# Token embedding: position rows added by TensorE, evictions on ScalarE, low halves of the pixels on VectorE

## The edit

VectorE no longer evicts: `by_act(g)` is `GI` for every group, so ScalarE evicts all four images of a group with a scale only, and TensorE first writes the position rows into the bank, as an identity product of fp16 high and low parts, 384 columns wide. VectorE makes the low halves of the pixels; GpSimd keeps two small operations a group. The 18-row product has 128 rows, with weights that are zero outside the group's 18 (`w_of`). The token buffers `h` are three, not two. The chain has eight parts, one with each of groups 0 to 7, and the taps are made with groups 8 to 13 (`KG` = 8). The first fold and the first `low_rows` come ahead of the loop, and the identity is loaded at the start.

```diff
+XG = C * GT
+EARLY, FEW = NG, 2
+NH = 3
+def by_act(g):
+    return GI if g < EARLY else FEW
...
-        KG, NK = 5, NCG // GI
+        KG, NK = 8, NCG // GI
...
@@ scalar
+            def evict(g):
+                i = g % NH
+                if g >= NH:
+                    act.wait_ge(s[f"h_out{i}"], 32 * (g // NH))
+                    act.wait_ge(s["u_ready"], g - NH + 1)
+                    act.wait_ge(s["stats_ready"], g - NH + 1)
+                for m in range(GI - by_act(g), GI):
+                    act.wait_ge(s["tokens_ready"], GI * g + m + 1)
+                    nc.scalar.mul(h[i][:, m].rearrange("p k d -> p (k d)"), ps[0:HALF, GI * (g % 2) + m, 0:2 * D],
+                                  1.0 / SCALE).then_inc(s["h_act"], 1)
...
+            rest_high(0)
+            act.wait_ge(s["w_ready"], 1)
+            for j in range(QG):
+                last = nc.scalar.mul(w_of[:, j], w_x[:], signs[:, 2 + j:3 + j])
             for step in range(NG + 3):
-                if step < NG and step % QG == 0:
+                if 0 < step < NG and step % QG == 0:
                     rest_high(step // QG)
                 if step < NG:
                     split(step)
+                if 0 <= step - 3 < NG:
+                    normal(step - 3)
+                if 0 <= step - 1 < NG:
+                    evict(step - 1)
                 if 0 <= step - 2 < NG:
                     store(step - 2)
-                if 0 <= step - 3 < NG:
-                    normal(step - 3)
                 if 0 <= step - 2 - KG < NK:
                     taps_out_of(step - 2 - KG)
@@ gpsimd
-            def low(g):
-                for c in range(C):
-                    n = C * g + c
-                    pool.wait_ge(s["xh_ready"], n + 1)
-                    nc.gpsimd.tensor_tensor(xl[g % 2][:, c], xa[n % NSLOT][:], xh[g % 2][:, c],
-                                            ALU.subtract).then_inc(s["xl_ready"], 1)
...
@@ tensor
+                    first = m < GI - by_act(g)
+                    if not first:
+                        for part in (add_h, add_l):
+                            nc.tensor.matmul(ps[0:HALF, bank, 0:2 * D], ident[0:HALF, 0:HALF], part[:], start=(part is add_h),
+                                             stop=False, skip_group_check=True)
                     for k in range(2):
...
-                        last = nc.tensor.matmul(out, es[g // QG % 2][p, t], w_x[p], start=False, stop=True)
+                        last = nc.tensor.matmul(out, es[g // QG % 2][:, t], w_of[:, j], start=False, stop=True,
+                                                skip_group_check=True)
@@ vector
+            def low(g):
+                for c in range(C):
+                    n = C * g + c
+                    dve.wait_ge(s["xh_ready"], n + 1)
+                    nc.vector.tensor_tensor(xl[g % 2][:, c], xa[n % NSLOT][:], xh[g % 2][:, c],
+                                            ALU.subtract).then_inc(s["xl_ready"], 1)
...
+                nc.vector.tensor_scalar(nm[i][:], mv[i][:, :, 0:1], -1.0, None, ALU.mult)
+                nc.vector.tensor_scalar(ve[i][:], mv[i][:, :, 1:2], EPS, None, ALU.add).then_inc(s["ve_ready"], 1)
...
+            fold(0)
             dve.wait_ge(s["whi_ready"], 1)
...
+            low_rows(0)
...
             for at in range(NG + 2):
-                if at < NG:
+                if 0 < at < NG:
                     fold(at)
                     if at % QG == 0:
                         low_rows(at // QG)
                 if 0 <= at - 2:
                     finish(at - 2)
+                if at < NG:
+                    low(at)
                 chain(at)
```

More of the change, by code:

```diff
@@ L154, in pieces_of, with evictions, all_evictions @@
     return views
+def by_act(g):
+    return GI if g < EARLY else FEW
+def evictions(g, m):
+    a = sum(by_act(n) for n in range(g))
+    if m >= GI - by_act(g):
+        return "h_act", a + m - (GI - by_act(g)) + 1
+    return "h_dve", GI * g - a + m + 1
+def all_evictions(g):
+    a = sum(by_act(n) for n in range(g + 1))
+    return (("h_act", a), ("h_dve", GI * (g + 1) - a))
 def toeplitz_slots(area):
@@ L194, in embed @@
         w_x = sb("w_x", [ROWS, D], F16)
-        signs = sb("signs", [ROWS, 2])
+        w_of = sb("w_of", [ROWS, QG, D], F16)
+        signs = sb("signs", [ROWS, 2 + QG])
         kf = sb("kf", [CG * KA, NCG, CG * KB])
@@ L208, in embed @@
         xe = [sb(f"xe{i}", [ROWS, GT]) for i in range(2)]
[L209 to L213, removed]
+        half = spare[:, 0:4 * XG // 2].bitcast(F16)
+        xh, xl = ([half[:, i * XG:(i + 1) * XG].rearrange("p (c t) -> p c t", c=C) for i in n] for n in ((0, 1), (2, 3)))
+        eh = sb("eh", [ROWS, GT], F16)
+        esb = sb("esb", [ROWS, 2, GT], F16)
+        es = [esb[:, i] for i in range(2)]
+        add_h = sb("add_h", [HALF, 2 * D], F16)
+        add_l = sb("add_l", [HALF, 2 * D], F16)
         add = sb("add", [HALF, 2, D])
         pos = sb("pos", [HALF, 2, D])
-        at = 4 * C * GT // 2 + 4 * GT // 2
+        at = 4 * XG // 2
         size = GI * 2 * D
         h = [spare[0:HALF, at + i * size:at + (i + 1) * size].rearrange("p (m k d) -> p m k d", m=GI, k=2)
-             for i in range(2)]
+             for i in range(NH)]
         st = sb("st", [HALF, GI * 2, 6])
-        mv = [sb(f"mv{i}", [HALF, GI * 2, 2]) for i in range(2)]
+        mv = [sb(f"e_mv{i}", [HALF, GI * 2, 2]) for i in range(NH)]
         mhalf = sb("mhalf", [HALF, GI * 2, 1])
[L223 to L228, removed]
+        ve = [sb(f"e_ve{i}", [HALF, GI * 2, 1]) for i in range(NH)]
+        nm = [sb(f"e_nm{i}", [HALF, GI * 2, 1]) for i in range(NH)]
+        rs = [sb(f"e_rs{i}", [HALF, GI * 2, 1]) for i in range(NH)]
+        nb = [sb(f"e_nb{i}", [HALF, GI * 2, 1]) for i in range(NH)]
+        ident = consts["ident"]
         ps = ctx.enter_context(nc.psum_tensor("ps", [128, 2 * GI, 512], F32))
@@ L233, in embed @@
         names = ("loaded_w", "loaded_a", "loaded_c", "pos_in", "pws_ready", "wps_ready", "whi_ready", "w_ready",
-                 "hc_ready", "cmv_ready", "cve_ready", "crs_ready", "uc_ready", "vector_done", "powers_ready",
+                 "cmv_ready", "cve_ready", "crs_ready", "uc_ready", "vector_done", "powers_ready",
                  "kf_ready", "zero_ready", "taps_out", "k0_in", "yc_ready", "out_done",
-                 "add_ready", "folded", "xh_ready", "xl_ready", "eh_ready", "es_ready", "tokens_ready",
-                 "h_ready", "stats_ready", "mv_ready", "ve_ready", "rs_ready", "mr_ready", "nb_ready", "const_ready",
-                 "u_ready", "h_out0", "h_out1")
+                 "folded", "xh_ready", "xl_ready", "eh_ready", "es_ready", "tokens_ready",
+                 "h_act", "h_dve", "stats_ready", "mv_ready", "ve_ready", "rs_ready", "nb_ready", "const_ready",
+                 "u_ready", "h_out0", "h_out1", "h_out2")
         s = {name: sem(name) for name in names}
@@ L307, in _ @@
             act.dma_start(signs[:], io["signs"][:]).then_inc(s["loaded_c"], 16)
+            act.dma_start(ident[:], io["ident"][:]).then_inc(s["loaded_c"], 16)
             act.dma_start(add[:], io["pos"][0]).then_inc(s["pos_in"], 16)
@@ L320, in rest_high @@
                 act.wait_ge(e_in[m % 2], 16 * (m // 2 + 1))
-                nc.scalar.copy(eh[m % 2][:], xe[m % 2][:]).then_inc(s["eh_ready"], 1)
+                if m >= 1:
+                    act.wait_ge(s["es_ready"], m)
+                nc.scalar.copy(eh[:], xe[m % 2][:]).then_inc(s["eh_ready"], 1)
+            def evict(g):
[8 more added lines that the diff above has]
+                                  1.0 / SCALE).then_inc(s["h_act"], 1)
             def store(g):
-                act.wait_ge(s["h_ready"], GI * (g + 1))
+                for name, count in all_evictions(g):
+                    if count:
+                        act.wait_ge(s[name], count)
                 rows = resid.rearrange("(b l) d -> b l d", l=SEQ)[GI * g:GI * (g + 1), 1:SEQ]
@@ L327, in store @@
                     act.dma_start(rows[:, k * HALF:(k + 1) * HALF].rearrange("b l d -> l b d"),
-                                  h[g % 2][:, :, k]).then_inc(s[f"h_out{g % 2}"], 16)
+                                  h[g % NH][:, :, k]).then_inc(s[f"h_out{g % NH}"], 16)
             def normal(g):
@@ L336, in normal @@
                 for n in range(2 * GI):
-                    last = nc.scalar.activation(u[0:HALF, n % 2, GI * g + n // 2], h[g % 2][:, n // 2, n % 2],
-                                                ACT.Identity, bias=nb[g % 2][:, n], scale=rs[g % 2][:, n])
+                    last = nc.scalar.activation(u[0:HALF, n % 2, GI * g + n // 2], h[g % NH][:, n // 2, n % 2],
+                                                ACT.Identity, bias=nb[g % NH][:, n], scale=rs[g % NH][:, n])
                 last.then_inc(s["u_ready"], 1)
             def taps_out_of(r):
-                act.wait_ge(s["h_ready"], GI * (KG + r + 1))
+                for name, count in all_evictions(KG + r):
```

(125 more changed lines are left out.)

## The program it belongs to

```python
def tok(x, freq_weight_h, freq_weight_w, proj_w, proj_b, cls_token, pos):   # x: 64 x 3 x 224 x 224
    xf = rfft2(patches_16x16(x), norm='ortho').real * freq_weight_h[:, None] * freq_weight_w
    out = concatenate([cls, xf.reshape(B, 196, -1) @ proj_w.T + proj_b], 1) + pos
h = tok(...)                                        # 64 x 197 x 192
h = h + attn(layernorm(h), A_re, A_im, B, C, delta) # K = sum_n coef * exp(dA * l); causal convolution of 197 taps
h = h + ffn(layernorm(h), ...)                      # 8 experts, top 2, and a shared expert
```

## The kernel as it stood

| | |
|---|---|
| time, median of 3 runs | 1261.13 us (1257.78 to 1263.29) |
| profiled execution: time, span | 1271.13 us, 1269.3 us |
| TensorE, VectorE, ScalarE, GpSimd busy, whole span | 84%, 74%, 46%, 58% |
| first token product; last one | 34.71 us; 249.65 us |
| TensorE waiting for the low halves (L370), whole block | 50.1 us |
| VectorE in the chain's five parts | 29.2 to 44.1, 46.8 to 59.7, 67.2 to 79.3, 86.7 to 99.0, 108.8 to 118.1 us |
| VectorE in one group, around 80 us | folds 2.75, evictions 1.95, statistics 2.18 and 0.64 us |
| three folds (L568), around 177 us | 5.01 us |
| start to start of two 128x98 by 128x192 products | 0.16 us at 150 us, 0.08 us at 160 us |
| one group of TensorE, taps among it | 16.9 us from 128 to 158 us, then 11.07 us |
| granted clock: 125 to 155 us, 165 to 245 us | 0.50, 1.00 |
| statistics of the last group, its normalising | 250.56 to 253.4 us, 256.03 to 259.6 us |

### Its profile

One profiled execution on the slowest core, in us unless ns is written; L12 is line 12 of the kernel. 1 busy time (PEld: TensorE's weight loads), 2 busy tenths in 40 slices (PEclk: granted clock), 3 DMA queues, 4 the chain that ended last, 5 costly groups with the idle time before them and its releaser, 6 DMA issues. The chain is left out here.

```text
span 1269.3 us, 27635 instructions
## 1 busy us (share of the span) xinstructions
PE 1068.1 (84%) x8823; PEld 737.7 (58%) x8824; DVE 937.6 (74%) x2719; ACT 587.7 (46%) x1091; POOL 735.7 (58%) x762
## 2 busy tenths in 40 slices
PE   2764999877357799999999999699999999993997
PEld 2553777676334466666666666456666666661665
DVE  6999689822254888878878886568888888881888
ACT  1123456532243566555555554145555555551332
POOL 1346678600025677877777786237777777774553
PEclk9977599978779899999999999899999999995999
DMA  6453778897898636323433321634444444433997
GB/s 217 152 191 128 267 240 284 216 248 145 155 206 203 162 102 161 98 79 97 108 91 96 99 71 55 191 92 128 119 128 130 127 125 127 140 108 94 317 311 235
DMA packets 213274, 198.10 MB, mean 156 GB/s; under 512 B 69728, under 2 KB 192130, under 8 KB 212926
## 3 DMA queue, kind: packets, MB, share of 16 engines
q1 hardware_dynamic: 179048, 144.88, 41.3%
q0 software_dynamic: 19488, 39.17, 9.0%
q10 hardware_dynamic: 14646, 12.87, 4.5%
HBM read 123.58 MB, written 74.41 MB: 156 GB/s over the span
## 5 line engine op out<-in xcount | busy, mean ns | idle before, releaser
L1630 POOL DMA_INDIRECT parts<-unit_yu,unit_token x208 | 215.6, 1036 | 74.3 <-issue 74.0
L1193 POOL DMA_INDIRECT routed<-rows_w,slot x198 | 213.9, 1080 | 68.3 <-issue 68.1
L448 PE MATMUL ps<-w_hi,spare 128*98 128x192 f16 x384 | 110.1, 287 | 50.1 <-POOL spare L370 50.1
L1043 PE MATMUL pso<-ffn_w_hi,hh 128*128 128x192 f16 x480 | 119.2, 248 | 33.9 <-DVE hl L1379 30.1
L370 POOL TENSOR_TENSOR spare<-area,spare 128x784 f16<-128x784 f32 x48 | 89.7, 1895 | 85.2 <-ACT spare L317 85.2
L1374 DVE SCALAR_TENSOR_TENSOR hf<-psu,sg 128x512 f32<-128x512 f32 x120 | 82.8, 690 | 70.7 <-PE psu L1028 43.9
L1116 ACT ACTIVATE sg<-psg 128x512 f32<-128x512 f32 x120 | 71.8, 599 | 125.7 <-PE psg L1028 125.7
L1043 PE MATMUL pso<-ffn_w_hi,hl 128*128 128x192 f16 x480 | 119.0, 248 | 0.0
L1043 PE MATMUL pso<-ffn_w_lo,hh 128*128 128x192 f16 x480 | 119.0, 248 | 0.0
L1028 PE MATMUL psg<-xt,ffn_w_hi 128*128 128x512 f16 x360 | 118.9, 385 | 0.0
L1028 PE MATMUL psu<-xt,ffn_w_hi 128*128 128x512 f16 x360 | 118.6, 384 | 0.0
(11 more groups left out here) (246 smaller groups left out, 3174.5 us busy)
## 6 DMA issues: line engine op xcount, KB each, us to landing
unit_xu<-routed SPq DMA_DIRECT2D x53, 392.0 KB
area<-in_xa_dram SPq DMA_DIRECT2D x48, 392.0 KB, 4.7
area<-in_xb_dram SPq DMA_DIRECT2D x48, 392.0 KB, 5.9
end_part<-parts SPq DMA_DIRECT2D x48, 384.0 KB, 5.9
resid<-spare ACTq DMA_DIRECT2D x32, 294.0 KB
hin<-resid SPq DMA_DIRECT2D x24, 384.0 KB
yin<-mixed SPq DMA_DIRECT2D x96, 96.0 KB
area<-taps SPq DMA_DIRECT2D x12, 600.2 KB
```

The source lines that it names most:

```text
L448: nc.tensor.matmul(out, xh[i][:, c, t], w_hi[:, c], start=(c == 0), stop=False)
L1043: last = nc.tensor.matmul(o, hx[m % 2][:, ts], wd[k][:, m], start=(a == 0 and m == 0 and t % 2 == 0), stop=(a == 2 and m == NSH - 1), skip ...
L1193: nc.gpsimd.indirect_dma_start(out=routed[:, :], out_offset=bass.IndirectOffsetOnAxis(ap=slot[q][:, k, t:t + 1], axis=0), in_=rows_w[q][:, ...
L1630: nc.gpsimd.indirect_dma_start(out=parts[:, :], out_offset=bass.IndirectOffsetOnAxis(ap=token[q][:, k:k + 1], axis=0), in_=y[q][:, k, :], ...
```

## Expected

VectorE was taken to bound the embedding up to about 118 us, SyncE's exposed row the convolution's start: 221 + 34.4 + 3.8 gives 259, less about 3 is 256, 5 us gained. Forecast 1256 us, range 1245 to 1269.

## Measured

New time over old: 1.0147, so slower.

| | before | changed |
|---|---|---|
| time, median | 1261.19 us (10 runs, 1257.78 to 1268.75) | 1282.85 us (10 runs, 1273.26 to 1286.24) |
| profiled execution, span | 1269.3 us | 1272.4 us |
| last token product starts | 249.65 us | 247.96 us |
| last copy of taps; SyncE stores them from | 212.4 us; 223.00 us | 239.44 us; 240.00 us |
| first convolution product | 261.24 us | 271.43 us |

The ratio is 1.0147, 95% interval 1.0113 to 1.0181: 1.5% slower, which is 18.5 us; the medians differ by 22 us. The two profiled spans differ by 3 us only: the profiled execution of before took 10 us longer than its median (1271.13 us), and that of the changed kernel 8 us less than its median (1274.48 us).

A forecast was written before the change was run, and what follows sets the result against it.

The forecast's parts named there:

- VectorE's groups: contention goes, 15.3 us a group, group 8 at 145 us: Token embedding: without GpSimd's contention VectorE needs 8.7 us plus its chain share, 15.3 us a group; group 8 at 145, against 173.5.
- TensorE's work for each image stays even: Token embedding: the position product adds 2 x 0.16 us per image, gaps round the 18-row product (2 x 0.2) go.
- Token products end near 227 us: End of TensorE's token products in the embedding: near 227 us, 23 us earlier than 250.
- six groups at 10.4, two at 8.7, and 5 for the clock: TensorE's last eight embedding groups: six with taps at 10.4 us, two at 8.7, plus some 5 us at half clock.
- The last copy comes with group 14, near 221 us, and SyncE's row behind it is exposed: Before convolution: last taps copy about 6 us before token products end; SyncE's 34.4 us of stores and loads no longer hidden.
- 34.4 less 3: SyncE's row of stores and loads before convolution: 34.4 us as before, about 3 us less through less crowded transfers.
- The 3.8 us added behind it: Between the end of SyncE's row and the first convolution product: 3.8 us.
- From 261 us of before: Base of the comparison: convolution follows token embedding at 261.24 us in the kernel before.
- A convolution at 256 us: First convolution product at 256 us in the changed kernel, so 5 us gained.
- a TensorE at half clock through groups 8 to 11: Slower case in the embedding: token products end at 240 us, exposed row, kernel at 1269 us; chance of slower 0.21.

## Review

### Why the prediction was wrong

Predicted: 1256 us, 5 us faster. Measured: 1282.85 us against 1261.19, 22 us slower by the medians and 1.5% (18.5 us) by the ratio. The main cause: ScalarE copies finished taps out of PSUM at the end of its step, behind the evictions that this change gave it. TensorE waits for that copy six times, and the last copy comes at 239.4 us. A row of 31 us of stores and loads on SyncE's queue follows it and must run before the convolution. With that one copy moved to the head of ScalarE's step, and nothing else, the kernel took 1256.43 us, ratio 0.9965 to before: 26 us back by the medians, and the convolution started 22 us earlier.

- *VectorE's groups: contention goes, 15.3 us a group, group 8 at 145 us.* Right for VectorE, near in size. Copies in the chain take 0.20 us and three folds 2.75 us; group 8 began at 150.4 us. (Eight groups at 15.3 from 27 us make 149.4, so most of this miss is in the sum.) The Trainium skill's page "SBUF — State Buffer", section "SBUF: two separate sides", describes a pair of ports that GpSimd shares with VectorE, where VectorE runs in a two-port mode or has two inputs from SBUF; whoever starts first holds it for a whole instruction. The trace of before agrees: VectorE's operations of 0.20 and 0.21 us took 1.70 and 1.68 us beside GpSimd's subtractions.
- *TensorE's work for each image stays even.* Right: 2.71 us with taps against 2.77, and 1.98 against 2.17 without.
- *Token products end near 227 us.* This is the step that failed: 248 us. (Its own terms, 145, six groups at 10.4, two at 8.7, and 5 for the clock, add to 230.) It took the eight last groups as a sum of TensorE's own work. In fact they took 97.8 us from 150.4 us: six groups with taps at 10.8 and two at 7.9 make 80.8, and 9.6 us are six waits of 1.6 us for ScalarE's copy of taps, which the sum had at nothing. The other 7 us are matmuls at half clock: 1.9 us at the start of group 8, after a wait of 7.8 us for low halves, and some 5 us after three of the six waits. The granted clock was 0.84 from 190 to 205 us; with the copy moved it was 1.00 from 155 us to the last product, which started at 232 us. The diff showed the cause: in the list of ScalarE's step the copy stands behind `evict(step - 1)`, which ends only with TensorE's group in progress, while TensorE's next group waits for it. ScalarE was busy 9 of 15 us there; its work fitted, its order did not. The prediction did place the last copy behind the evictions of group 14, but did not ask what waits for the copies.
- *The last copy comes with group 14, near 221 us, and SyncE's row behind it is exposed.* Right in mechanism; the copy came at 239.4 us, 18 us late, as the last token product was 21 us late and the copy stood 8.5 us, not 6, ahead of it. The row ran from 240.00 to 270.74 us, 30.7 us, where 34.4 less 3 was forecast. The 3.8 us added behind it were 0.7: in the profile of before something other than the row came last, as ScalarE still normalised until 259.6 us, 2 us after the row's end. TensorE stood 23.2 us between token products and convolution against 11.3. With late taps alone put into the kernel before, it got 0.45% slower (1267.4 us) although its last token product came at 232.1 us, where another profiled execution of before, of typical time, had it at 241.2: the exposed row took that gain back (convolution at 253.2 us against 252.7), and some 6 us more were lost behind the start of the convolution. With early taps put back into the changed kernel it took 1266.56 us, ratio 1.006.
- *From 261 us of before.* The stage of before was read from one execution in which TensorE ran 30 us at a granted clock of 0.50 while it was never idle. That execution took 1271 us, the median is 1261. Another one, of 1262 us, started the convolution at 252.7 us. A convolution at 256 us, as forecast, would thus have been 3 us later than in that one and not 5 earlier. This put 8.5 us of gain into the sum that a typical execution does not give; a warning stood in the table, whose profiled time is 10 us above the median.

From 252.7 us (before, the execution of 1262 us) to 271.4 us (the changed kernel) the 18.7 us split so: 6.8 us by which the last token product comes later, and 11.9 us more between it and the convolution. Of the 11.9, 9.4 went with early taps (13.8 us in place of 23.2); the other 2.5 are not the row, and were not traced.

The strongest way to the other side that was named, a TensorE at half clock through groups 8 to 11, was not what happened: the granted clock was 1.00 from 155 to 185 us. The half-clock stretches came later, and were short. The rule of the Trainium skill's page "TensorE: Matmul & The Clock Gate", section "What's actually happening", is that activity lifts the clock from 1.2 to 2.4 GHz and idling lets it fall. The traces agree in part: with the copy moved, TensorE had no wait from 180 to 225 us, and the granted clock was 1.00 there. They differ in the profile of before with which this text begins, where TensorE was never idle from 128 to 158 us and the granted clock stayed at 0.50; there the measurement decides, and why the clock stayed low is open.

### What to carry to other kernels

Before work is given to an in-order engine, write down its list for one step and mark what each other engine waits for: anything that frees a buffer for the next group belongs ahead of the operations that end only with the present group. When a by-product is moved later in a pipeline, add the whole chain of transfers that hangs on it to its new time and compare with the end of the stage, since it may be hidden now and exposed then. And when the profiled execution is far above the median, look for what it has that others lack before its times are used as a base.

### What the runs showed of the hardware

GpSimd's small power operation (98x8) takes 1.64 us when VectorE is idle. Beside VectorE's new run of six operations with two SBUF inputs, 5.4 us long, it took up to 6.72 us. These lines count minimum, median and longest (ns) in the changed kernel, and then in the kernel before:

```profile
L420 POOL TENSOR_TENSOR e_rs<-e_ve,mhalf x16: 1636/4738/6719, 53.3 to 252.0; 98x8 f32<-98x8 f32 x16
```

```profile
L382 POOL TENSOR_TENSOR rs<-ve,mhalf x16: 1637/2247/2250, 67.6 to 253.8; 98x8 f32<-98x8 f32 x16
```

The contention had thus not gone but changed sides; here it cost next to nothing, as from 30 to 330 us ScalarE waited for GpSimd's result once, 0.9 us. And a TensorE that had been idle for only 1.60 us at 188.07 us ran from about 188.6 to 192 us with its products 0.16 us apart instead of 0.08, while a wait of 1.58 us before 216.34 us was followed by full rate. Three of the six such waits were followed by half rate and three were not, and in the second profiled execution of the changed kernel it was the same three (granted clock 0.62, 0.66 and 0.67 in the 4 to 5 us around them, 1.00 around the others). What tells them apart is open.
